# Splitting the conversion of the second turned plane of softmax weights between VectorE and ScalarE

**Trace summary.** How to read it: one execution, slowest core, us unless ns; L and a number is a source line. 1 busy time by engine, 2 the same in 40 slices (tenths; PEclk the granted TensorE clock), 3 DMA queues, 4 the chain that set the end, 5 groups by cost and what they waited for, 6 DMA issues and landing times.

```text
span 1558.4 us, 25672 instructions
## 1 busy us (share of the span) xinstructions
PE 1526.5 (98%) x8368; PEld 1328.7 (85%) x8368; DVE 1317.3 (85%) x2820; ACT 1130.2 (73%) x2516; POOL 962.2 (62%) x1208
## 2 busy tenths in 40 slices
PE   7999999999999999999999999999999999999997
PEld 6878888888888888888888888888888877888885
DVE  6888888888888888888888888888888878788888
ACT  5777787777777877787777777777777875555553
POOL 2667666766676667666766676667566754454444
PEclk9999999999999999999999999999999999999999
DMA  8455555556554645464546554655566541111100
GB/s 288 86 87 89 85 119 89 89 89 119 96 98 88 118 88 89 89 116 88 89 89 121 90 103 82 122 89 88 99 119 128 103 126 41 42 41 51 45 15 27
DMA packets 458629, 144.81 MB, mean 93 GB/s; under 512 B 435456, under 2 KB 449792, under 8 KB 458496
## 3 DMA queue, kind: packets, MB, share of 16 engines
q1 hardware_dynamic: 458496, 143.18, 47.7%
HBM read 25.70 MB, written 8.39 MB: 22 GB/s over the span
## 4 chain that ended last, share of the span: by engine, by line
PE 49%; DVE 23%; ACT 15%; issue 7%; DMA 3%; POOL 1%; SPq 0%; DVEq 0%; ACTq 0%
PE ring L791 24%; PE ring L865 8%; PE ring L1442 7%; ACT probs L512 6%; PE out_ps L879 5%; DVE probs L700 5%; DVE pT_lo L687 4%; PE out_ps L1466 3%; ACT half_hi L476 3%; DVE kT_lo L673 3%; ACT kT_hi L458 2%; ACT zT_hi L458 2%; DVE v_lo L673 2%; DVE probs L706 1%; DMA turned_hi<-half_hi 1%
## 5 line engine op out<-in xcount | busy, mean ns | idle before, releaser
L421 POOL TENSOR_TENSOR half_lo<-probs,half_hi 128x512 f16<-128x512 f32 (+3 forms) x512 | 507.7, 1022 | 18.4 <-DMA turned_lo<-half_lo 15.7
L415 POOL TENSOR_SCALAR probs<-probs,row_inv 128x512 f32<-128x512 f32 (+3 forms) x512 | 265.0, 537 | 405.7 <-DVE row_inv L709 405.7
L512 ACT ACTIVATE probs<-probs,neg_max 128x512 f32<-128x512 f32 (+3 forms) x512 | 284.6, 556 | 271.4 <-DVE neg_max L706 270.7
L706 DVE CUSTOM_DVE_ANT_0 probs<-probs,key_rel 128x512 f32<-128x512 f32 (+3 forms) x512 | 264.8, 536 | 56.6 <-DVE probs L700 2.0
L700 DVE TENSOR_SCALAR probs<-ring 128x512 f32<-128x512 f32 (+1 forms) x384 | 227.4, 592 | 2.9 <-POOL half_lo L421 2.3
L476 ACT CAST half_hi<-probs 128x512 f16<-128x512 f32 (+3 forms) x512 | 207.8, 458 | 3.5 <-DMA turned_hi<-half_hi 2.8
L482 ACT ACTIVATE pT_hi<-turned_hi 128x1664 fp32r<-128x1664 f16 x128 | 204.4, 1597 | 0.0
L1070 POOL TENSOR_TENSOR kept_lo<-hid,kept_hi 128x512 fp32r<-128x512 f32 x62 | 103.4, 1694 | 141.8 <-ACT kept_hi L1134 141.8
L687 DVE TENSOR_SCALAR pT_lo<-turned_lo 128x1664 fp32r<-128x1664 f16 x128 | 177.3, 1385 | 1.2 <-DMA turned_lo<-half_lo 1.0
L791 PE MATMUL ring<-kT_hi,qT_hi 128*128 128x512 f32 (+3 forms) x512 | 168.7, 330 | 5.6 <-DVE kT_lo L673 5.5
L791 PE MATMUL ring<-kT_lo,qT_hi 128*128 128x512 f32 (+3 forms) x512 | 166.1, 324 | 0.0
(11 more groups left out here) (167 smaller groups left out, 4055.6 us busy)
## 6 DMA issues: line engine op xcount, KB each, us to landing
xin<-x SPq DMA_DIRECT2D x8, 512.0 KB, 4.8
attn_T<-out_T SPq DMA_DIRECT2D x7, 512.0 KB, 3.9
x<-x SPq DMA_DIRECT2D x7, 512.0 KB, 4.0
attn_in<-attn_T SPq DMA_DIRECT2D x7, 512.0 KB, 4.9
out<-y_out SPq DMA_DIRECT2D x7, 512.0 KB, 3.0
wq_raw<-wqT SPq DMA_DIRECT2D x4, 512.0 KB, 9.8
wk_raw<-wkT SPq DMA_DIRECT2D x4, 512.0 KB, 10.4
wv_raw<-wvT SPq DMA_DIRECT2D x4, 512.0 KB, 10.9
```

Of the source, the lines that this page charges most:

```text
L415: pool.tensor_scalar(blk, blk, row_inv[:, n:n + 1], PROB_SCALE, ALU.mult, ALU.mult).then_inc(probs_ready, 1)
L421: pool.tensor_tensor(half[1][:, cols], probs[:, AREA[i]:AREA[i] + WIDTH[i]], half[0][:, cols], ALU.subtract).then_inc(half_lo_ready, 1)
L512: act.activation(blk, blk, ACT.Exp, bias=neg_max[:, i:i + 1], scale=-1.0, accum_out=row_sum[:, n:n + 1]).then_inc(exp_done, 1)
L706: dve.tensor_tensor_reduce(blk, blk, key_rel[:, S - WIDTH[i]:S], -SLOPE[h], 3e38, ALU.add, ALU.min, neg_max[:, i:i + 1]).then_inc(max_read ...
```

**Old kernel.**

- time, median of 3: 1561.58 us (1559.27 to 1561.69)
- time of the profiled execution: 1560.33 us
- its span: 1558.4 us
- TensorE busy: 1526.5 us (98%)
- VectorE busy: 1317.3 us (85%)
- ScalarE busy: 1130.2 us (73%)
- GpSimd busy: 962.2 us (62%)
- conversion of the high plane, ScalarE, x128: 204.4 us, 1597 ns each
- conversion of the low plane, VectorE, x128: 177.3 us, 1385 ns each

**Reference program.**

```python
h = _layernorm(x, axis=-1) * (1 + ca) + sa
q, k, v = h @ Wq.T, h @ Wk.T, h @ Wv.T           # 16 heads of 128
scores = clip(q @ k.T / sqrt(128), -1024, 1024) + alibi_and_causal_mask
attn = softmax(scores)
z = attn @ v
x = x + ga * (z @ Wo)
...
h = silu(x2 @ w_gate) * (x2 @ w_up)              # two of four kept, then @ w_down
```

**Patch.** For heads from the eleventh turn on, except the last, VectorE converts only the four places of the first tile of keys (512 columns). ScalarE converts those of the other three tiles (384, 256 and 128 columns) in three instructions behind its conversion of the high plane. `attend` waits before each of these tiles for its part, and the next turn of the low plane waits for both engines.

```diff
--- before.py
+++ after.py
@@ -258,6 +258,7 @@
     turned_lo_landed = sem("turned_lo_landed")
     pT_hi_ready = sem("pT_hi_ready")
     pT_lo_ready = sem("pT_lo_ready")
+    pT_lo_rest_ready = sem("pT_lo_rest_ready")
     out_summed = sem("out_summed")
     gate_picked = sem("gate_picked")
     out_taken = sem("out_taken")
@@ -276,6 +277,22 @@
     HI_IN_SLOT = {0: (7, 8), **{g: (8 + g,) for g in range(1, 8)}}
     LO_IN_SLOT = {0: (5, 6), **{g: (6 + g,) for g in range(1, 10)}}
     GATE_STEPS_FROM = 10
+
+
+
+    WHOLE_THROUGH = 10
+
+    def shared_through(heads):
+
+        return max(0, min(heads, HEADS - 1) - WHOLE_THROUGH)
+
+    def is_shared(heads):
+
+        return shared_through(heads) > shared_through(heads - 1)
+
+    def at_keys(j):
+
+        return slice(4 * j, 3 * (TT - 1) + j + 1, 3)
 
 
     GATE_STEPS = [(k, step) for k in (GA, GB) for step in range(4)] + [(CB, 4)]
@@ -337,6 +354,8 @@
             turn(0, turned_hi_landed)
             if g > 0:
                 sp.wait_ge(pT_lo_ready, g)
+                if is_shared(g):
+                    sp.wait_ge(pT_lo_rest_ready, (TT - 1) * shared_through(g))
             sp.wait_ge(half_lo_ready, g * TT + TT)
             turn(1, turned_lo_landed)
 
@@ -481,6 +500,11 @@
             act.wait_ge(turned_hi_landed, 16 * heads)
             act.activation(pT[0][:, :, :], turned[0][:, :, :], ACT.Copy,
                            scale=1.0 / PROB_SCALE).then_inc(pT_hi_ready, 1)
+            if is_shared(heads):
+                act.wait_ge(turned_lo_landed, 16 * heads)
+                for j in range(1, TT):
+                    act.activation(pT[1][:, at_keys(j), :], turned[1][:, at_keys(j), :], ACT.Copy,
+                                   scale=1.0 / PROB_SCALE).then_inc(pT_lo_rest_ready, 1)
 
         def pick_gates(b):
             act.wait_ge(out_taken, KT * (b + 1))
@@ -684,7 +708,8 @@
 
         def pT_lo(heads):
             dve.wait_ge(turned_lo_landed, 16 * heads)
-            dve.tensor_scalar(pT[1][:, :, :], turned[1][:, :, :], 1.0 / PROB_SCALE, None,
+            places = at_keys(0) if is_shared(heads) else slice(0, PLACES)
+            dve.tensor_scalar(pT[1][:, places, :], turned[1][:, places, :], 1.0 / PROB_SCALE, None,
                               ALU.mult).then_inc(pT_lo_ready, 1)
 
         def slot(g):
@@ -859,9 +884,10 @@
             pe.wait_ge(pT_lo_ready, g + 1)
             bank = claim(("z", g))
             for j in range(TT):
-                at_keys = slice(4 * j, 3 * (TT - 1) + j + 1, 3)
+                if j > 0 and is_shared(g + 1):
+                    pe.wait_ge(pT_lo_rest_ready, (TT - 1) * shared_through(g) + j)
                 vj = [t[:, g // 2 % 2, j, g % 2 * DH:(g % 2 + 1) * DH] for t in v]
-                for n, (l, r) in enumerate(split_passes(vj[0], vj[1], pT[0][:, at_keys, :], pT[1][:, at_keys, :])):
+                for n, (l, r) in enumerate(split_passes(vj[0], vj[1], pT[0][:, at_keys(j), :], pT[1][:, at_keys(j), :])):
                     mm = pe.matmul(bank[:, j * P:S].rearrange("p (a n) -> p a n", n=P), l, r,
                                    start=(j == 0 and n == 0), stop=(j == TT - 1 and n == 2))
             mm.then_inc(ring_filled, 1)
```

**Forecast.** TensorE was taken to bound the stage of heads. With 3.5 us won at the layernorms, 2 us lost where the output is taken and a little won at late DMAs, net 1 to 4 us: 1558.5 us, range 1552 to 1567.

**Effect.** The kernel now needs 0.88% less time.

The changed kernel took 1547.01 us (median of 4, 1546.05 to 1548.20) against 1560.82 us: ratio 0.9912, 95% interval 0.9897 to 0.9927, so 13.8 us faster. 1558.5 us had been forecast, with a range of 1552 to 1567 us.

A forecast was written before the change was run, and what follows sets the result against it.

The forecast's parts named there:

- An earlier row maximum: Ordinary slots: exponentials begin some 0.4 us earlier, which a slot bound by TensorE can't turn into time.
- 9.25 us between two exponentials: Stage of heads: the first exponential of one slot follows that of the slot before at 9.25 us, with TensorE the limit.
- from 643.9 us on the chain holds TensorE alone: Stage of heads: from 643.9 us on the chain was said to hold only TensorE, a sign that it is the limit.
- The size of the waits: TensorE's two queues over 1,100 us: some 20 us of waits, all that a faster VectorE or ScalarE can win.
- The layernorm slots: Slots with the layernorm, where VectorE is the chain: about 0.5 us won at the scores, seven times, 3.5 us.
- The single slots elsewhere: Slots late by a transposing DMA: they gain a little, with no number given.
- The forecast loss of 2 us in the slots that take the output: ScalarE has no pause there; another 1.0 us of work costs 0.3 us, seven times: 2 us.
- The row maxima were to come 0.4 us earlier: Ordinary slot: VectorE's conversion saves about 0.85 us, half given back at the subtraction for v, held by ScalarE's v_hi.
- the estimated 0.5: VectorE's conversion, cut from 1,664 to 512 columns: from 1.35 us to an estimated 0.5 us.
- TensorE was busy for 99.3 to 100 us of every 100: Stage of heads: TensorE's busy time, at a granted clock of 1.00, given as the sign that TensorE is the limit.

**Why the prediction was wrong.**

The main cause of the 13.8 us is that VectorE's part of the slot's loop got shorter. With that part alone, the other tiles left unconverted and no work added to ScalarE, the kernel took 1545.9 us against 1558.6 us. With VectorE's time put back, by twelve tiny operations of 0.85 us together, the changed kernel took 1565.3 us against 1557.5 us; with twenty it took 1599.0 us. Five of them, 0.34 us, cost nothing (1546.0 us against 1558.6), and the trace still showed VectorE waiting 0.61 us for TensorE's scores.

1. An earlier row maximum was to be worth nothing in an ordinary slot, "which a slot bound by TensorE can't turn into time". This step failed. I read 9.25 us between two exponentials as TensorE's period. It was a round of the loop of VectorE and ScalarE (low part of k, conversion, low part of v, clamp, row maxima, exponentials, high parts, and the next low part of k); TensorE's own period, by its first score matmuls, is 9.37 us. Most ordinary slots did take 9.37 us, but the loop was only 0.12 us shorter. A slot made late for any reason was made up at 0.12 us a slot, and the next disturbance found it still late. After the change VectorE waits up to 0.81 us for the scores, and lateness is made up at some 0.7 us a slot: its round directly behind a layernorm took 8.66 us where it took 9.24. Slots over 9.42 us, away from the layernorms, fell from 22 to 1 of 92.

   The sign stood in the profile before. The prediction read that "from 643.9 us on the chain holds TensorE alone", which is so until 781 us. Over the whole span the chain was TensorE to 49%, VectorE to 23% and ScalarE to 15%, and it ran without TensorE from 476.9 to 643.9 us and from 781.0 to 1,102.4 us, with VectorE's conversion in it.

2. The size of the waits. The two queues of TensorE showed 20.1 us of waits, and I took them rightly for about all that could be won, but booked only a fraction of them. They fell to 7.0 us, by 13.1 us, beside 12.1 us between the two profiled executions. The other kernels bear this out: against the changed kernel, the waits of the one with twelve tiny operations were longer by 19.2 us and its span by 17.1 us, and with twenty by 54.6 and 51.1 us. With VectorE's part alone they fell just as far, so they had one main cause, a loop almost without slack, and should have been taken nearly whole.

3. The layernorm slots were put at 3.5 us (seven stalls at the scores, 0.5 us each) and gave 7.2 us in the trace: 4.7 in the slots directly behind the layernorm's, where that stall lies, 1.5 in those behind them and 1.1 in the layernorm's own. Lateness from before the layernorm and behind it wasn't counted. The single slots elsewhere, "a little" in the forecast, gave 4.9 us.

4. The forecast loss of 2 us in the slots that take the output, where ScalarE had no pause, didn't come: they took 9.37 us each after, where they took 9.42 before. In the changed kernel's trace the first exponential of such a slot (662.00 us) began 0.6 us behind its row maximum, but the pause of 0.50 us before the second exponential was gone in exchange, and the next low part of k was ready 1.26 us ahead of its matmul, as in other slots. The prediction had left that second pause out. VectorE's part alone gave a ratio of 0.9917 and the full change 0.9912, so ScalarE's added work cost nothing beside a loop with slack. In a kernel in which ScalarE did the extra conversions and VectorE still did all of its own, 1.32 us of added work cut the pause from 1.50 to 0.32 us, and the time went up by 0.1% (0 to 0.19%).

5. The row maxima were to come 0.4 us earlier. The conversion and the low part of v gave 0.48 us: the conversion took 0.78 us and not the estimated 0.5, but the low part of v was held by ScalarE's high part, as forecast (done at 658.32 us; the low part began at 658.35), and could hardly have begun earlier. The prediction missed a second gain: the pass with the first row maximum no longer overlapped GpSimd's low half and took 0.69 us where it had taken 1.01. Its mean over 200 to 1,200 us went from 894 to 736 ns.

6. That TensorE was busy for 99.3 to 100 us of every 100 was taken as proof that it was the limit. That busy time can't show it: with twenty tiny operations added on VectorE it was still 99.5 of 100, in a kernel that was 3.4% slower than the changed one (1599.0 against 1547.0 us, from two sets of runs). The Trainium skill, in "Perfetto Trace Analysis", section "Identifying the Most-Contended Engine", says that matmul busy time is a poor measure of how near TensorE is to its peak, since its instructions are pipelined, and points to the busy share of weight loads, among others. The traces here agree: in the stretch from 600 to 700 us the weight loads were busy for 86.98 us before, 88.91 us after, and 85.51 us with the twenty operations.

GpSimd gained too (1621 to 1091 ns for its block of 384 columns), but a kernel that gave 0.44 us of it back stayed at 1547.4 us.

What stays open: how the gain divides between the shorter conversion and the faster row-maximum pass, since no run parted the two (in the kernel with the extra GpSimd work the pass took 804 ns on average instead of 736, and the gain stayed), and whether the waits tile by tile in the sum are worth anything against one wait for all.

**What to carry to other kernels.**

Where several engines run in a pipeline, work out the period of each loop by itself, and the period of TensorE from the starts of a matmul that comes once in each round, not from its busy time. A second loop that is only 1.3% shorter, as here, is hardly slack: it gave back 0.12 us a round, and TensorE's scattered short waits were the bill. Read the chain over the whole span, and not one window of it: one that leaves the busiest engine for hundreds of microseconds shows a second loop. To find out what an engine's time is worth, put idle operations on it in several doses and look in the trace for the wait that they must use up first.

**What the runs showed of the hardware.**

VectorE and GpSimd slow each other where their instructions overlap. GpSimd's subtraction over 384 columns took 1621 ns beside VectorE's conversion of 1,664 columns, and 1091 ns beside the one of 512 columns followed by other work. The Trainium skill, "GPSIMD Engine Reference", section "Specifications", lists GpSimd's SBUF interfaces as shared with VectorE, with contention for VectorE instructions in a 2-port mode or with two SBUF inputs. The traces agree for the row-maximum pass, which reads two tiles: 1.01 us beside GpSimd's low half, 0.69 us behind it. No run here shows in which mode the conversion is. The conversion of 512 columns took 0.78 us in a slot in which it began behind GpSimd's low half (657.56 and 656.87 us) and 0.43 us in one in which it began just ahead of it (525.20 and 525.25 us). Conversions that are cut to 31% of their columns (1,664 to 512) kept 57% of their time (1385 to 786 ns): the first part of the long one ran beside the same GpSimd work. Twelve reciprocals of three columns, of 144 ns each in the trace, overlapped and took 0.85 us in all.
